# One-hot rows of two neighbouring tiles interleaved for the degree counts of a four-stage graph network

## The diff under test

The one-hot rows of tiles 2v and 2v+1 are stored element by element in turn: the innermost dimension of the buffers, two long, is now the tile of the pair. The row of 0 to 127 that keys are compared with holds every number twice, and the keys of two neighbouring tiles are read side by side where one key was read again for a whole row before. TensorE reads every second element of a pair's rows. For the destination count one instruction still writes the rows of 14 tiles. For the source count the rows of two tiles are written by one instruction, seven of 256 elements and seven of 196 per partition and group, in place of one of 1,792 and one of 1,372.

```diff
-        iota_h = sb("iota_h", [P, P], BF16)
+        iota_pair = sb("iota_pair", [P, P, 2], BF16)
...
-        hot_lo = big[:, 5 * T:5 * T + HOT].bitcast(BF16).rearrange("p (h u c) -> p h u c", h=2, u=U)
-        hot_hi = big[:, 5 * T + HOT:5 * T + HOT + U * J].bitcast(BF16).rearrange("p (h u c) -> p h u c", h=2, u=U)
+        hot_lo = big[:, 5 * T:5 * T + HOT].bitcast(BF16).rearrange("p (h v c w) -> p h v c w", h=2, v=U // 2, w=2)
+        hot_hi = big[:, 5 * T + HOT:5 * T + HOT + U * J].bitcast(BF16).rearrange("p (h v c w) -> p h v c w", h=2, v=U // 2, w=2)
...
-                    ins = pe.matmul(counts, hot_lo[:, h, u], hot_hi[:, h, u], start=False, stop=False, skip_group_check=True)
+                    ins = pe.matmul(counts, hot_lo[:, h, u // 2, :, u % 2], hot_hi[:, h, u // 2, :, u % 2], start=False, stop=False, skip_group_check=True)
...
-            step.up(nc.vector.tensor_copy(iota_h[:], iota_i[:]))
+            step.up(nc.vector.tensor_copy(iota_pair[:], iota_i[:].unsqueeze(2).to_broadcast([P, P, 2])))
...
-            def hot(target, key, at, n, width):
-                return tt(target, iota_h[:, 0:width].unsqueeze(1).to_broadcast([P, n, width]),
-                          key[:, at].unsqueeze(2).to_broadcast([P, n, width]), ALU.is_equal)
+            def hot(target, key, at, width):
+                shape = [P, target.shape[1], width, 2]
+                return tt(target, iota_pair[:, 0:width].unsqueeze(1).to_broadcast(shape),
+                          key[:, at].rearrange("p (v w) -> p v w", w=2).unsqueeze(2).to_broadcast(shape), ALU.is_equal)
...
-                    hot(hot_lo[:, h], dst_lo, bass.ds((i * 2 + h) * U, U), U, P)
-                    hot(hot_hi[:, h], dst_hi, bass.ds((i * 2 + h) * U, U), U, J).then_inc(hot_ready, 1)
+                    hot(hot_lo[:, h], dst_lo, bass.ds((i * 2 + h) * U, U), P)
+                    hot(hot_hi[:, h], dst_hi, bass.ds((i * 2 + h) * U, U), J).then_inc(hot_ready, 1)
...
-                            hot(hot_lo[:, s % 2], src_lo, bass.ds(n * U, U), U, P)
-                            hot(hot_hi[:, s % 2], src_hi, bass.ds(n * U, U), U, J).then_inc(count_ready, 1)
+
+                            for pair in range(U // 2):
+                                hot(hot_lo[:, s % 2, pair:pair + 1], src_lo, bass.ds(n * U + 2 * pair, 2), P)
+                                ins = hot(hot_hi[:, s % 2, pair:pair + 1], src_hi, bass.ds(n * U + 2 * pair, 2), J)
+                            ins.then_inc(count_ready, 1)
```

More of the change, by code:

```diff
@@ L47 @@
 BN_EPS = 1e-5
+assert U % 2 == 0
 assert BN_PARTS * BN_LEN == N and BN_LEN <= 512
```

## The program it belongs to

```python
deg = jax.ops.segment_sum(jnp.ones_like(dst, dtype=x.dtype), dst, num_segments=n)   # dst and loops
dinv = jnp.where(deg > 0, jax.lax.rsqrt(deg), 0.0)
# layer of kind gcn
h = x @ W
msg = h[src] * (dinv[src] * dinv[dst])[:, None]
out = jax.ops.segment_sum(msg, dst, num_segments=n) + b
# network 2: an edge network
edge_output = silu(concat(x[src], x[dst]) @ W1 + silu(t[:, None] * Wt + bt) + b1) @ W2 + b2
update = concat(edge_output[:, :d], edge_output[:, d:])
x_new = jax.ops.segment_sum(update, concat(src, dst), num_segments=n)
# network 4, three times: h = segment_sum(x[src] * w, dst) + x, two matmuls, batch norm, relu
# after each network: x = layernorm(x + network(x))
```

## Baseline

| what | value |
|---|---|
| median of 3 runs | 26024.21 us (26020.37 to 26055.32) |
| the profiled execution's own time | 26038.86 us |
| its span in the profile | 26037.0 us |
| GpSimd (POOL) busy | 18867.1 us, 72% |
| VectorE (DVE) busy | 8897.4 us, 34% |
| TensorE (PE) busy | 2079.0 us, 8% |
| one-hot rows (line 1016), all of them | 448 instructions, 779.1 us busy |
| gathers of the nine passes (line 458) | 14,112 instructions, 13571.7 us busy |
| chain that ended last | POOL 65%, issue 26%, DVE 3%, PE 3% |

### Profiler output for the unedited kernel

The page is one execution under the profiler, slowest core; times in us unless marked ns, Lnnn a source line. Parts: engine busy times, 40 slices in busy tenths (PEclk is TensorE's granted clock), DMA queues, the critical chain, the costliest instruction groups (busy, mean ns, idle before and its releaser), DMA issues.

```text
span 26037.0 us, 137330 instructions
## 1 busy us (share of the span) xinstructions
PE 2079.0 (8%) x10124; PEld 1665.8 (6%) x10124; DVE 8897.4 (34%) x27437; ACT 931.2 (4%) x1379; POOL 18867.1 (72%) x18343
## 2 busy tenths in 40 slices
PE   2000100000100021111111200010010001001001
PEld 2000100000100021111111200010010000001001
DVE  7444122222222245555555422222223322332333
ACT  0000000000000011111111000000000000000000
POOL 2777677777677778888888577767757776776775
PEclk9999999999999975555555555555555555555555
DMA  3111222222222234444444422212212211221221
GB/s 111 49 48 48 61 78 78 69 78 78 61 52 52 52 91 100 99 99 100 99 100 100 128 55 52 52 45 52 52 38 53 52 50 48 52 52 45 53 52 42
DMA packets 1143020, 1743.19 MB, mean 67 GB/s; under 512 B 390041, under 2 KB 609059, under 8 KB 1142800
## 3 DMA queue, kind: packets, MB, share of 16 engines
q0 software_dynamic: 763520, 710.75, 15.8%
q1 hardware_dynamic: 379456, 1032.02, 11.0%
HBM read 868.05 MB, written 876.33 MB: 67 GB/s over the span
## 4 chain that ended last, share of the span: by engine, by line
POOL 65%; issue 26%; DVE 3%; PE 3%; DMA 1%; POOLq 1%; ACT 1%; DVEq 0%; SPq 0%; ACTq 0%
POOL rows L458 51%; POOL by_src L507 9%; POOL rows L493 4%; POOL agg L482 1%; DVE big L1016 1%; PE ps_main L669 1%; PE ps_out L684 1%; DMA agg<-partial,nidx 0%; PE ps_main L663 0%; PE ps_out L695 0%; PE ps_main L761 0%; DVE rows L1398 0%; PE ps_main L718 0%; ACT hT L816 0%; DVE stats L1218 0%
## 5 line engine op out<-in xcount | busy, mean ns | idle before, releaser
L458 POOL DMA_INDIRECT rows<-table,idx x14112 | 13571.7, 962 | 5160.1 <-issue 5160.1
L1128 DVE SCALAR_TENSOR_TENSOR rows<-rows,mask_g 128x64 f32<-128x64 f32 x14112 | 4027.1, 285 | 9285.0 <-DMA rows<-table,idx 7294.2
L507 POOL DMA_INDIRECT by_src<-big,add_idx x1568 | 2553.3, 1628 | 489.8 <-issue 476.4
L493 POOL DMA_INDIRECT rows<-table_s,idx x1568 | 1670.8, 1066 | 478.0 <-issue 477.0
L1123 DVE TENSOR_TENSOR rows<-rows,edge_w 128x896 f32<-128x896 f32 x336 | 367.0, 1092 | 3349.5 <-DMA rows<-table,idx 3349.5
L650 PE MATMUL ps_last<-rows,chain 128*128 128x64 f32 x18 | 6.2, 446 | 16038.3 <-DVEq L1132 16038.3
L482 POOL DMA_INDIRECT agg<-partial,nidx x882 | 858.2, 973 | 538.8 <-issue 324.5
L737 PE MATMUL ps_main<-big,own 128*128 128x128 f32 x3136 | 725.4, 425 | 4443.6 <-ACT big L864 4443.6
L650 PEld LDWEIGHTS ps_last<-rows,chain 128*128 128x128 f32 x18 | 4.6, 313 | 16039.8 <-DVEq L1132 16039.8
L737 PEld LDWEIGHTS ps_main<-big,own 128*128 128x128 f32 x3136 | 678.0, 328 | 4491.0 <-issue 4491.0
L1016 DVE TENSOR_TENSOR big<-iota_h,big 128x1792 bf16<-128x1792 bf16 x448 | 779.1, 1801 | 14.6 <-PEq L624 0.5
(11 more groups left out here) (185 smaller groups left out, 4677.0 us busy)
## 6 DMA issues: line engine op xcount, KB each, us to landing
partial<-rows SPq DMA_DIRECT2D x1008, 448.0 KB, 2.5
rows<-table,idx POOLq DMA_INDIRECT x14112, 2.4
fill_t<-zeros SPq DMA_DIRECT2D x224, 448.0 KB, 3.3
big<-sorted_src_row SPq DMA_DIRECT2D x196, 512.0 KB, 4.7
big<-fill_t SPq DMA_DIRECT2D x196, 512.0 KB, 5.7
partial<-own SPq DMA_DIRECT2D x196, 512.0 KB, 2.8
by_src<-zeros SPq DMA_DIRECT2D x112, 448.0 KB, 4.4
big<-by_src SPq DMA_DIRECT2D x112, 448.0 KB, 6.4
```

The source lines that it names most:

```text
L458: pool.indirect_dma_start(out=rows[:, s, u * F:(u + 1) * F], out_offset=None, in_=table, in_offset=bass.IndirectOffsetOnAxis(ap=idx[:, s, ...
L493: pool.indirect_dma_start(out=rows_s[:, h, u * H:(u + 1) * H], out_offset=None, in_=table_s, in_offset=bass.IndirectOffsetOnAxis(ap=idx1[: ...
L507: pool.indirect_dma_start(out=by_src[u], out_offset=bass.IndirectOffsetOnAxis(ap=add_idx[:, h, u:u + 1], axis=0), in_=merged[:, h, u * H:( ...
L1128: step.up(nc.vector.scalar_tensor_tensor(rows[:, s, u * F:(u + 1) * F], before, mask_g[:, s, u:u + 1], rows[:, s, u * F:(u + 1) * F], ALU. ...
```

## Forecast, written ahead of the run

The prediction took VectorE to bound the destination count and GpSimd to pace the first pass. Savings of 185 + 115 = 300 us gave 25725 us, predicted as 25730 us, range 25690 to 25790 us.

## Measured

The kernel now needs 1.1% less time.

The changed kernel took 25769.83 us (median of four runs, 25734.49 to 25782.75) beside 26039.76 us of the kernel before on the same chips. The ratio is 0.989, with a 95% interval of 0.9878 to 0.9902: 270 us less by the medians.

What follows compares the result with a forecast made beforehand.

Steps and rivals of the forecast that it cites:

- the destination count: Count that every later step waits for: two elements per cycle on VectorE save 1.65 us in each of 112 groups, 185 us.
- the first pass: Gathers on GpSimd: loss under the source count's one-hot rows falls from 1.29 to 0.25 us a group, about 115 us back.
- TensorE, said to pay nothing for reading every second element: In the destination count: TensorE needs about 1.3 us a group, under VectorE's 1.8, with no price for the stepped reads.
- The strongest way to slower: Source count's one-hot rows: gapless short instructions lock out GpSimd; 26360 us, or near 25990 at double rate; slower overall 0.04.

## Review

### Why the prediction was right

The sum was 185 us from the destination count and 115 us from the first pass, 300 in all. The kernel gave 270: the first term came out, the second gave 84 us.

**The destination count, said to give 185 us: right.** The step was that two adjacent bf16 elements innermost in all three operands double the rate at which VectorE writes elements, and that everything waits for this count. The instructions of 1792 and 1372 elements fell from 2018 and 1580 ns to 1084 and 866 ns, a group from 3.44 to 1.79 us, and the first gather started at 271.9 us instead of 458.2, 186 us earlier. With the destination count alone changed, the kernel took 25830.93 us, 186 us less than the 26017.33 us of the kernel before beside it. That is the main cause of the measured 270 us, two thirds of it. The Trainium skill, "VectorE: DVE Perf Modes", section "What auto-detection actually checks", says that the engine takes the two-element mode by itself if every tensor is 16-bit with a step of 1 or -1; the trace agrees, with 0.52 ns an element in place of 1.04, and it shows that an innermost dimension of two is enough for it.

**TensorE, said to pay nothing for reading every second element: right.** A matmul took 278 ns on average where it was 280, and fourteen took 1.30 us both before and after, under VectorE's 1.79.

**The first pass, said to give back about 115 us: right in kind, too large in size.** It gave 84 us: a group of 14 gathers fell from 18.93 to 18.18 us, with 17.57 as the floor that the second pass shows. Two things were off in the term. The cost before was read as 1.29 us a group, from two windows that each ran over the end of a pass; windows inside the passes give 1.36, so this error was small. The other was the failing step: that a gather under fourteen short instructions waits only for the one that runs, a loss of 0.25 us a group. The loss was 0.61 us. The first gather under the rows did lose 0.12 us at most, but the second, 1.8 to 2.2 us into them, lost 0.4 to 0.8 us in every group between 600 and 2200 us, because it got in only when the whole run was over. The time stayed in the range in spite of this step because the range allowed 60 us above the forecast and the step was worth 31 us; the mechanism of this term was not foreseen.

**The strongest way to slower, short instructions without a gap that never let GpSimd in: it exists, but here it hits one gather of a group.** It would have put the changed kernel near 25990 us had it held GpSimd for the whole 2.6 us. The runs show what sets it. With short instructions every 0.19 us and no gap, the late gather was held, at two elements per cycle (up to 0.8 us, to the end of a run of 2.7 us) and at one (up to 3.4 us, to the end of a run of 5.3 us; that kernel, the one before with the source rows split by single tiles, took 26177.94 us, 159 us more than before). With an instruction every 0.31 us (the source rows of the kernel before split by two tiles) it wasn't held, and the kernel took 25884.77 us, 133 us less than before, from splitting alone. With one wait after the eighth of the changed kernel's fourteen short instructions, which left a gap of 0.24 us, it wasn't held either: a group of 14 gathers took 17.61 us and the time to 25689.69 us in one run. The Trainium skill, "SBUF — State Buffer", section "Who interferes with whom", says that a VectorE instruction with two inputs in SBUF contends with a GpSimd instruction that reads SBUF, and that the other blocks until the first is done. The trace of the kernel before agrees (a gather under the 1,792-element instruction took 2.02 us in place of 0.94 and ended 0.83 us after that instruction), but the run of short instructions doesn't: there the gather waited past the ends of several instructions.

**The split of the source rows.** In the changed kernel it brought nothing over the interleaving: left as two long instructions at the double rate, the source rows cost 0.19 us a group (17.76 less 17.57) in place of 0.61, 47 us less over the 112 groups. That kernel took 25705.63 us, 312 us less than the 26017.33 us of the kernel before beside it, where the changed one gained 270 us beside its own. So of the 84 us none needs the split, though at the single rate of 1.04 ns an element a split by two tiles was worth 133 us.

What stays open is why a run of short instructions lets the gather in during its first microsecond and holds it later. The runs show that it depends on how closely the instructions follow each other (with which their length changed), on the position in the run and on a gap; the cause behind that is not shown.

### What to carry to other kernels

If VectorE compares a broadcast key with a row in bf16, an operand that repeats one value along the innermost dimension can cost half the rate (1.04 ns an element here, where 0.52 was possible); interleave two independent rows so that all operands have two neighbours innermost, and let TensorE read them with a step of two, which cost nothing here (278 ns a matmul against 280). If GpSimd issues gathers at the same time, look at the lengths of the single gathers by where they start under VectorE's work: few long instructions at the double rate, or short ones with a wait between them, cost it little, while a long row of very short ones without a gap can cost more than the long instructions they replace.

### What the hardware showed that was not expected

- Short VectorE instructions every 0.19 us without a gap held a gather until the end of the run, past the ends of several instructions, for up to 0.8 us (14 instructions) and 3.4 us (28 instructions). Every 0.31 us they did not: 0.02 us at most for gathers 1.8 us or more into a run of 4.4 us.
- A single gap of 0.24 us in the run removed the hold. Six gaps made VectorE's part 2 us longer and GpSimd's group 0.57 us shorter (18.18 to 17.61).
- A gather was held only near its start: whatever the stall, it ended 0.8 us after the instruction or run that held it, of its usual 0.94 us, and in all these kernels a gather that had started 0.34 us or more ahead of the one-hot rows lost 0.06 us at most.
